# Query and keys of the first pair of heads made at the end of the query layer

**Trace summary.** One profiled execution on the slowest core, in us unless ns is written; L12 is line 12 of the kernel. 1 busy time (PEld: TensorE's weight loads), 2 busy tenths in 40 slices (PEclk: granted clock), 3 DMA queues, 4 the chain that ended last, 5 costly groups with the idle time before them and its releaser, 6 DMA issues. The chain is left out here.

```text
span 366.3 us, 6726 instructions; the slowest of 8 cores (364.8 to 366.3 us)
## 1 busy us (share of the span) xinstructions
PE 345.6 (94%) x2163; PEld 282.1 (77%) x2163; DVE 258.3 (71%) x653; ACT 225.1 (61%) x524; POOL 198.6 (54%) x206
## 2 busy tenths in 40 slices
PE   7998899999999989889999999989999888999897
PEld 7775678888878877768888888878786656777786
DVE  5788797877776744789678786754657847778735
ACT  3679785676675646677656767546732558777613
POOL 2425667877887243558778779718642303343500
PEclk9999999999999999999999999999998999999999
DMA  7100000000000020000000000008000000000000
GB/s 180 45 0 1 2 0 2 2 2 1 0 2 0 0 68 1 2 0 2 1 1 2 1 2 0 1 8 268 16 0 3 0 0 2 3 2 2 2 0 17
DMA packets 6987, 5.83 MB, mean 16 GB/s; under 512 B 1060, under 2 KB 6438, under 8 KB 6824
## 3 DMA queue, kind: packets, MB, share of 16 engines
q1 hardware_dynamic: 6948, 5.39, 5.1%
q10 hardware_dynamic: 4, 0.00, 0.0%
HBM read 5.26 MB, written 0.13 MB: 15 GB/s over the span
## 5 line engine op out<-in xcount | busy, mean ns | idle before, releaser
L1125 POOL TENSOR_TENSOR g_dgl<-g_dg,g_dgh 128x512 fp32r<-128x512 f32 x28 | 36.3, 1295 | 21.7 <-ACT g_dgh L1193 21.7
L1125 POOL TENSOR_TENSOR g_dul<-g_du,g_duh 128x512 fp32r<-128x512 f32 x32 | 41.5, 1296 | 5.4 <-ACT g_duh L1187 5.4
L1125 POOL TENSOR_TENSOR g_hl<-work,g_hh 128x512 fp32r<-128x512 f32 x32 | 41.5, 1298 | 3.2 <-ACT g_hh L1206 3.2
L1173 ACT ACTIVATE work<-g_G 128x512 f32<-128x512 f32 x30 | 18.0, 600 | 36.6 <-PE g_G L67 36.5
L2068 POOL TENSOR_SCALAR t_pr<-t_pr,t_rinv 128x512 f32<-128x512 f32 (+1 forms) x32 | 18.3, 585 | 30.2 <-DVE t_rinv L2255 30.1
L1455 DVE TENSOR_TENSOR g_hTl<-g_H,g_hTh 128x512 fp32r<-128x512 f32 x31 | 21.4, 689 | 17.7 <-ACT g_hTh L1200 17.6
L1434 DVE SCALAR_TENSOR_TENSOR work<-work,g_G 128x512 f32<-128x512 f32 x30 | 20.4, 680 | 12.4 <-ACT work L1173 9.4
L1193 ACT ACTIVATE g_dgh<-g_dg 128x512 fp32r<-128x512 f32 x32 | 20.3, 633 | 10.0 <-DVE g_dg L1485 10.0
L1485 DVE TENSOR_TENSOR g_dg<-g_B,g_w 128x512 f32<-128x512 f32 x32 | 21.8, 682 | 4.1 <-PE g_B L67 4.1
L1200 ACT ACTIVATE g_hTh<-g_H 128x512 fp32r<-128x512 f32 x31 | 18.8, 605 | 6.9 <-PE g_H L1309 6.9
L2096 ACT ACTIVATE t_pr<-t_pr,t_nmin 128x512 f32<-128x512 f32 (+1 forms) x32 | 19.5, 611 | 4.7 <-DVE t_nmin L2249 4.7
(11 more groups left out here) (421 smaller groups left out, 1098.8 us busy)
## 6 DMA issues: line engine op xcount, KB each, us to landing
raw_wqkv<-in_w_qkv SPq DMA_DIRECT2D x1, 1536.0 KB, 7.2
x<-in_x SPq DMA_DIRECT2D x4, 256.0 KB, 6.0
raw_we<-in_We SPq DMA_DIRECT2D x1, 512.0 KB, 4.9
wout<-in_w_out SPq DMA_DIRECT2D x1, 512.0 KB
mask<-in_mask SPq DMA_DIRECT2D x1, 384.0 KB
gv<-in_ttt_gate SPq DMA_DIRECT2D x1, 256.0 KB, 6.9
gv<-in_ttt_val SPq DMA_DIRECT2D x1, 256.0 KB, 6.9
proj<-in_ttt_proj SPq DMA_DIRECT2D x1, 256.0 KB, 7.2
```

What stands on the lines that cost most here:

```text
L1125: pool.tensor_tensor(dst, src, high.bitcast(F32), ALU.subtract).then_inc(made, 1)
```

**Timings so far.**

| what | value |
|---|---|
| time, median of 3 (range) | 368.95 us (368.92 to 368.95) |
| profiled execution's own time | 368.02 us |
| span of its slowest core | 366.3 us (cores 364.8 to 366.3) |
| TensorE (PE) busy | 345.6 us, 94% |
| VectorE (DVE) busy | 258.3 us, 71% |
| ScalarE (ACT) busy | 225.1 us, 61% |
| GpSimd (POOL) busy | 198.6 us, 54% |
| granted TensorE clock, this core | 0.995 |

**Reference program.**

```python
xn = (x - mean) / jnp.sqrt(var + EPS) * g + b
qkv = xn @ w_qkv                                   # 128 -> 3 * 1024
q, k, v = jnp.split(qkv, 3, axis=-1)               # 16 heads of 64
dots = jnp.einsum('bhqd,bhkd->bhqk', q, k) * scale
dots = jnp.where(mask[None, None], dots, -jnp.inf) # causal by frames of 32 tokens
attn = jax.nn.softmax(dots, axis=-1)
out = jnp.einsum('bhqk,bhkd->bhqd', attn, v)
return out @ w_out + b_out
```

**Change tried.**

`Query` makes query and keys of pair 0 (the keys in two halves of 256 tokens) in its banks 6 and 7, ahead of and between the first values, and splits them into `qh`, `ql`, `kh`, `kl`, which are now allocated with the layer's other late tensors. The attention phase leaves them out, starts with the scores of pair 0, and each of its five groups of values comes one step later. The same arithmetic is done.

```diff
+    SCALE = DH ** -0.5
+
+    def first_query(self, pe, bank):
+
+        pe.wait_ge(self.s["xl"], 1)
+        at = slice(0, P)
+        mm3(pe, bank[:, 0:OWN_TOK], self.k.wh[:, at], self.k.wl[:, at], self.xh[:, self.cols(0)], self.xl[:, self.cols(0)]).then_inc(self.s["first_q"], 1)
+
+    def first_keys(self, pe, n, bank):
+
+        pe.wait_ge(self.s["xl"], n + 1)
+        at, tok = slice(HEADS * DH, HEADS * DH + P), self.cols(n)
+        mm3(pe, bank[:, tok], self.k.wh[:, at], self.k.wl[:, at], self.xh[:, tok], self.xl[:, tok]).then_inc(self.s["first_k"], 1)
+
+    def high_first_query(self, act, bank):
+        act.wait_ge(self.s["first_q"], 1)
+        act.activation(self.qh[:, 0, :], bank[:, 0:OWN_TOK], ACT.Copy, scale=-self.SCALE).then_inc(self.s["first_qh"], 1)
+
+    def high_first_keys(self, act, n, bank):
+        act.wait_ge(self.s["first_k"], n + 1)
+        act.activation(self.kh[:, 0, self.cols(n)], bank[:, self.cols(n)], ACT.Copy).then_inc(self.s["first_kh"], 1)
+
+    def low_first_query(self, dve, bank):
+        dve.wait_ge(self.s["first_qh"], 1)
+        dve.scalar_tensor_tensor(self.ql[:, 0, :], bank[:, 0:OWN_TOK], -self.SCALE, self.qh[:, 0, :].bitcast(F32), ALU.mult, ALU.subtract)
+
+    def low_first_keys(self, dve, n, bank):
+        dve.wait_ge(self.s["first_kh"], n + 1)
+        dve.tensor_tensor(self.kl[:, 0, self.cols(n)], bank[:, self.cols(n)], self.kh[:, 0, self.cols(n)].bitcast(F32), ALU.subtract)
...
         T.high(act, 0, turned[0][0])
+        T.high_first_query(act, self.bank(6))
+        T.high_first_keys(act, 0, self.bank(7))
+        T.high(act, 1, turned[1][0])
         for n, (t, half, bank) in enumerate(first_values):
-            if n == 1:
-                T.high(act, 1, turned[1][0])
+            if n == 2:
+                T.high_first_keys(act, 1, self.bank(6))
             T.take_values(act, n, t, half, bank)
...
-        pe.wait_ge(T.s["xl"], 1)
+        T.first_query(pe, self.bank(6))
+        T.first_keys(pe, 0, self.bank(7))
+        T.turn(pe, 1, turned[1])
         for n, (t, half, bank) in enumerate(first_values):
-            if n == 1:
-                T.turn(pe, 1, turned[1])
+            if n == 2:
+                T.first_keys(pe, 1, self.bank(6))
             T.values(pe, t, half, bank)
...
         T.low(dve, 0, turned[0][1])
         T.norm(dve, 1)
+        T.low_first_query(dve, self.bank(6))
+        T.low_first_keys(dve, 0, self.bank(7))
         T.low(dve, 1, turned[1][1])
+        T.low_first_keys(dve, 1, self.bank(6))
...
         uses = []
         for s in range(NP):
-            uses += [("q", s), ("k", s)]
-            uses += [("v", s)] if s < len(later_values) else []
+            uses += [("q", s), ("k", s)] if s else []
+            uses += [("v", s - 1)] if 0 < s <= len(later_values) else []
         uses += [("o", n) for n in range(OWN)]
         place = {use: n for n, use in enumerate(uses)}
         emptied = {"q": "ql", "k": "kl", "o": "res"}
@@ -2031,7 +2072,7 @@
                 if before == "v":
                     e.wait_ge(T.s["v"], MADE + m + 1)
                 else:
-                    e.wait_ge(t[emptied[before]], m + 1)
+                    e.wait_ge(t[emptied[before]], m + (before == "o"))
...
-                def due(stage, lag, *which, pairs=NP):
-                    if 0 <= s - lag < pairs:
+                def due(stage, lag, *which, first=0, pairs=NP):
+                    if first <= s - lag < pairs:
                         stage(*which, s - lag)
                 step(due)
...
                 due(exps, 1, "L0")
                 due(take_p, 2, "L0")
-                due(take_v, 0, pairs=len(later_values))
+                due(take_v, 1, pairs=len(later_values))
                 due(exps, 1, "L1")
-                due(high_q, -1)
-                due(high_k, -1)
+                due(high_q, -1, first=1)
+                due(high_k, -1, first=1)
                 due(take_p, 1, "H0")
                 due(exps, 0, "H1")
                 due(exps, 0, "H0")
...
-                pe.wait_ge(t["ql"], pair + 1)
-                pe.wait_ge(t["kl"], pair + 1)
+                if pair:
+                    pe.wait_ge(t["ql"], pair)
+                    pe.wait_ge(t["kl"], pair)
...
                 due(scores, 0, "H")
-                due(project_q, -1)
+                due(project_q, -1, first=1)
                 due(turn, 1, "H0")
-                due(project_k, -1)
-                due(project_v, -1, pairs=len(later_values))
+                due(project_k, -1, first=1)
+                due(project_v, 0, pairs=len(later_values))
...
                 due(row_min, 0, "H0")
-                due(low_q, -1)
+                due(low_q, -1, first=1)
                 due(invert, 1, "L1")
                 due(row_min, 0, "H1")
-                due(low_k, -1)
+                due(low_k, -1, first=1)
```

More of the change, by code:

```diff
@@ L318, in late @@
     def late(self):
-        self.xT, self.shift = self.k.sb("t_xT", [P, SEQ]), self.k.sb("t_shift", [P, RT])
+        sb = lambda name, shape, dt=F32: self.k.sb("t_" + name, shape, dt)
+        self.xT, self.shift = sb("xT", [P, SEQ]), sb("shift", [P, RT])
+        self.qh, self.ql = (sb(n, [P, 2, OWN_TOK], F32R) for n in ("qh", "ql"))
+        self.kh, self.kl = (sb(n, [P, 2, SEQ], F32R) for n in ("kh", "kl"))
     def signals(self):
-        self.s = {n: self.k.nc.alloc_semaphore("t_" + n) for n in "ln var ready shift xn turned xT xh xl pv v".split()}
+        self.s = {n: self.k.nc.alloc_semaphore("t_" + n) for n in "ln var ready shift xn turned xT xh xl pv v first_q first_qh first_k first_kh".split()}
         self.n_ln = 0
@@ L2003, in attention_phase @@
         xh, xl, v = T.xh, T.xl, T.v
-        qh, ql = (sb(n, [P, 2, OWN_TOK], F32R) for n in ("qh", "ql"))
-        kh, kl = (sb(n, [P, 2, SEQ], F32R) for n in ("kh", "kl"))
+        qh, ql, kh, kl = T.qh, T.ql, T.kh, T.kl
         pr = sb("pr", [P, 2, 2, WIDTH])
@@ L2078, in high_q @@
             def high_q(pair):
-                act.wait_ge(t["pq"], pair + 1)
+                act.wait_ge(t["pq"], pair)
                 if pair > 1:
@@ L2086, in high_k @@
             def high_k(pair):
-                act.wait_ge(t["pk"], pair + 1)
+                act.wait_ge(t["pk"], pair)
                 act.activation(kh[:, pair % 2, :], bank("k", pair), ACT.Copy).then_inc(t["kh"], 1)
@@ L2235, in low_q @@
             def low_q(pair):
-                dve.wait_ge(t["qh"], pair + 1)
+                dve.wait_ge(t["qh"], pair)
                 dve.scalar_tensor_tensor(ql[:, pair % 2, :], bank("q", pair)[:, 0:OWN_TOK], -(DH ** -0.5),
@@ L2240, in low_k @@
             def low_k(pair):
-                dve.wait_ge(t["kh"], pair + 1)
+                dve.wait_ge(t["kh"], pair)
                 dve.tensor_tensor(kl[:, pair % 2, :], bank("k", pair), kh[:, pair % 2, :].bitcast(F32), ALU.subtract).then_inc(t["kl"], 1)
```

**Effect.** New time over old: 0.9970, so close to no change.

The changed kernel takes 367.9 us against 368.94 us, a ratio of 0.9970 (95% interval 0.9956 to 0.9984). Run once more beside the experiments it takes 368.23 us against 368.94 us, 0.9979 (0.9970 to 0.9988). In each comparison one or two executions of either kernel took 399 to 411 us, with the cores of one die at a mean granted clock of 0.82 to 0.93 where it is on record; they are in the medians and left out of all ratios, spans and counts. The profiled execution took 368.08 us, with a span of 366.3 us on its slowest core, the same span as before: that core had a stretch of half clock at 157 to 161 us, the slowest core before one at 281 to 285 us.

A forecast was written before the change was run, and what follows sets the result against it. TensorE was taken to set attention's pace once the pipeline is filled, hand-overs between TensorE, ScalarE and VectorE at its start. The terms -2.78 + 1.26 + 0.1 + 0.84 gave about -0.55 us: 368.4 us, range 367.8 to 369.1 us.

The forecast's parts named there:

- The opening goes away whole: At attention's start: the 2.78 us from its first matmul to the first scores disappear, and attention opens with the scores.
- The price at the layer's end: At the query layer's end: three more groups on TensorE, 1.26 us, plus about 0.1 us of waiting.
- The new wait: Before the second key half: new ScalarE and VectorE splits make TensorE wait another 0.1 us or so.
- The case against the change: At the layer's end: round trips delay second-half tokens and keys by a microsecond; scores 0.5 us earlier, about 369.3 us.
- 1.4 us was forecast: At attention's start: the first scores should start at about 297.9, 1.4 us earlier.
- The value groups one step later give back 0.84 us: In attention's step 4: it now holds a value group, so 6.55 us in place of 5.71 us, 0.84 us lost.
- The likeliest case: Whole kernel: a time within 0.2% of the kernel before, chance 0.58.

**Why the prediction was right in its sum, and where it was off.**

**The main cause.** The change gains about 0.6 us of execution because making, splitting and waiting for the query and the keys of the first pair costs 2.78 - 0.86 = 1.92 us at attention's start and only 1.32 us at the query layer's end. At attention's start they stood alone with one group of values: 2.78 us from the first projection to the first scores, of which 0.54 us were waits for the splits. With query and keys moved and the values left, that opening was 0.86 us, the one value group. With them made at both places the layer's end grew by 1.32 us and the kernel went from 368.94 to 370.25 us (the cores at full clock from 365.2 to 366.6 us). At the layer's end the same splits run under other work, two groups of values, and 0.19 us of waiting is all that is left.

**The opening goes away whole.** Right: the 2.78 us from attention's first matmul to its first scores are gone, and the first scores follow ScalarE's last copy by the same 0.31 us.

**The price at the layer's end: three groups of 0.42 us and about 0.1 us of waiting, 1.36 us.** Right in its sum, 1.32 us measured. The agreement is partly luck, since its two terms missed in opposite directions. The three new groups took 0.46, 0.36 and 0.45 us, but the groups of values took about 0.15 us less than before (0.77 and 0.69 us in place of 0.82 and 0.79 us for the first two): the first matmul behind a wait or behind transposes took 0.34 or 0.32 us before the change, where 0.23 us is the pace, and one of these two places fell to the query. That makes 1.12 us of matmuls, 1.26 us forecast. The new wait was 0.19 us, about twice the 0.1 us forecast. The wait comes as argued: VectorE splits query and first keys ahead of the second half of the tokens, and ends that at 296.24, 0.06 us before TensorE goes on. The case against the change, round trips that hold up the tokens and keys by a whole microsecond, did not come about. The scores started 1.46 us sooner after the turn of the tokens (7.72 in place of 9.18 us), 1.4 us was forecast.

**The value groups one step later give back 0.84 us.** Right: the step that gained one takes 6.54 us, 5.71 us before. Moved alone, they made the same 0.83 us come up in that step and saved nothing at the start, because the group had filled the time of the keys' split: the scores came 2.78 us after the first projection with and without it. Moved along with query and keys they are neutral: 368.23 us with the values moved, 368.27 us without. Within a group, at full clock, matmuls of 512 columns start every 0.23 to 0.24 us in all of this, but for the first. The Trainium skill, TensorE: Matmul & The Clock Gate, section "Back-to-back issue gap", has N / 2.4 GHz plus about 2.5 ns between starts on a warm array, for a matmul by itself; by it the estimate for 512 columns is 0.216 us, and the measured 0.23 us decides here.

**The total.** -0.55 us was forecast, 368.4 us; its terms add up to -0.58 us. The trace shows -0.64 us, the cores at full clock -0.6 to -0.7 us, the medians of the slowest core -1.04 us (ratio 0.9970, 0.9956 to 0.9984) and, in a second comparison, -0.71 us (0.9979, 0.9970 to 0.9988). The range of 367.8 to 369.1 us held 367.9 us, by 0.1 us only. The likeliest case, a change within 0.2%, did not come in the first comparison (0.30% faster), and in the second the ratio was at the border. What the argument lacked was the metric's own step: the time is that of the slowest of 8 cores, and which cores run a stretch of about 4 us at half clock moves it by about 2 us. How far the first comparison's 367.9 us lies below the forecast hangs on it. In the profiled execution after, a core with such a stretch at 157 to 161 us took 366.3 us, cores without one 364.3 to 365.1 us. These stretches lie ahead of the changed code.

**What to carry to other kernels.**

- Work that opens a pipelined phase can cost more than its matmuls: here its splits stood bare, since nothing of an earlier step covered them (1.92 us against 1.32 us elsewhere). Ask what the engines do while its hand-overs run, and put it where they have other work, in this case between the last independent groups of the phase before.
- Filler moved out of such an opening saved nothing as long as the hand-over stayed, and cost its full price, 0.83 us, in a step where TensorE never waits. With the hand-over gone its move was neutral.
- Where the time is the slowest core's, compare like cores from event to event inside the traces; a median over eight cores can carry as much of the clock's chance as of the change.

**What the runs showed of the hardware.**

- In the kernel that only moves the groups of values one step later, an idle piece of 1.50 us of TensorE, behind a query layer's end with idle pieces of 1.09 and 0.94 us, was followed by half clock in 3 of 8 cores of one execution. These three had been at half clock from 281 to 285 us and at full clock since; the five that had not been stayed at full clock. Why the two go together was not tried. On core 4 the first two score groups then lay 6.72 us apart (299.19 to 305.91), 4.57 us at full clock. A mean granted clock of 0.991 or 0.986 stood in 6 of that kernel's 40 core records, in none of the 176 of the kernel before. In the other kernels' profiled executions, whose longest idle piece there is 1.09 us, no core fell, though ten of those cores had had the stretch at 281 to 285 us. The Trainium skill, TensorE: Matmul & The Clock Gate, section "What's actually happening", has the gate at two levels, 1.2 and 2.4 GHz, set by how busy the engine has been; by that rule windows with a granted clock of 0.50 are at 1.2 GHz, and the traces agree: no window of 2 us shows less than 0.50.
- The loss is not the same everywhere: a stretch at half clock at 157 us went with a span of 366.3 us, one at 281 us with 365.5 us, in the same execution, where cores without one took 364.3 to 365.1 us. With query and keys made at both places, the three cores with the stretch at 157 us took 368.5 to 368.6 us, the others 366.3 to 366.6 us.
